# Inputs in the order of their use, and one program of gates, norm, projections and graph behind attention

**Trace summary.** How to read it: one execution, slowest core, us unless ns; L and a number is a source line. 1 busy time by engine, 2 the same in 40 slices (tenths; PEclk the granted TensorE clock), 3 DMA queues, 4 the chain that set the end, 5 groups by cost and what they waited for, 6 DMA issues and landing times. The chain is left out here.

```text
span 1419.2 us, 11276 instructions
## 1 busy us (share of the span) xinstructions
PE 1348.7 (95%) x3652; PEld 614.4 (43%) x3652; DVE 1017.8 (72%) x1216; ACT 954.7 (67%) x1048; POOL 46.6 (3%) x68
## 2 busy tenths in 40 slices
PE   6999999899999999999999999999979967999996
PEld 3544444355444444444444444444434343444442
DVE  2244333526699998999989999998748859466772
ACT  4455455317788988888898888988525545565563
POOL 0000000000010000100100101001000000000000
PEclk9899999999999999999999999999989978999998
DMA  9688888133324232233323324221071009888822
GB/s 364 246 274 278 279 273 294 68 107 136 128 96 156 90 136 102 105 134 109 143 89 124 129 89 163 89 89 60 0 303 45 30 4 366 304 304 305 298 80 61
DMA packets 55025, 228.81 MB, mean 161 GB/s; under 512 B 9976, under 2 KB 17336, under 8 KB 37432
## 3 DMA queue, kind: packets, MB, share of 16 engines
q1 hardware_dynamic: 52400, 225.55, 44.8%
q10 hardware_dynamic: 2568, 2.58, 0.5%
HBM read 223.82 MB, written 4.29 MB: 161 GB/s over the span
## 5 line engine op out<-in xcount | busy, mean ns | idle before, releaser
L1199 PE MATMUL t_y_ps<-mask,x_sb 128*128 128x512 f32 x1536 | 663.0, 592 | 0.3 <-DVE mask L1120 0.3
L1120 DVE TENSOR_TENSOR mask<-mask 128x1536 f32<-128x1536 f32 x256 | 450.3, 1760 | 2.0 <-ACT mask L1004 2.0
L1199 PEld LDWEIGHTS t_y_ps<-mask,x_sb 128*128 128x128 f32 x1536 | 290.1, 190 | 364.1 <-issue 342.9
L1004 ACT ACTIVATE mask<-mask,ones 128x1536 f32<-128x1536 f32 x256 | 399.7, 1562 | 0.0
L997 ACT ACTIVATE mask<-mask,pieces 128x512 f32<-128x512 f32 x352 | 241.3, 712 | 31.7 <-PE t_y_ps L1199 28.5
L380 PE MATMUL ns_ps<-pieces,x_sb 128*128 128x512 f32 x512 | 231.8, 607 | 11.0 <-DMA pieces<-in_adj_c 11.0
L1770 PE MATMUL p_ff_ps<-mask,p_g_all 128*128 128x512 f32 x512 | 223.7, 598 | 9.1 <-ACT mask L1709 9.1
L1106 DVE TENSOR_SCALAR mask<-mask,e_cols 128x512 f32<-128x512 f32 x416 | 189.0, 488 | 57.2 <-PE t_y_ps L1199 45.3
L380 PEld LDWEIGHTS ns_ps<-pieces,x_sb 128*128 128x128 f32 x512 | 96.7, 194 | 133.9 <-issue 131.9
L1770 PEld LDWEIGHTS p_ff_ps<-mask,p_g_all 128*128 128x128 f32 x512 | 97.6, 192 | 129.5 <-issue 120.3
L1709 ACT ACTIVATE mask<-mask 128x4096 f32<-128x4096 f32 x32 | 114.8, 3611 | 57.5 <-DVE mask L1666 57.5
(11 more groups left out here) (178 smaller groups left out, 631.9 us busy)
## 6 DMA issues: line engine op xcount, KB each, us to landing
pieces<-in_adj_c SPq DMA_DIRECT2D x64, 1024.0 KB, 5.0
mask<-in_adj_c SPq DMA_DIRECT2D x64, 1024.0 KB, 4.9
mask<-in_adj_t SPq DMA_DIRECT2D x32, 2048.0 KB, 8.6
mask<-scratch_shifts SPq DMA_DIRECT2D x8, 1536.0 KB, 8.1
mask<-in_x_t SPq DMA_DIRECT2D x1, 2048.0 KB, 16.5
scratch_ns_t<-ns_sb ACTq DMA_DIRECT2D x8, 256.0 KB, 5.8
p_g_x_t<-in_x_t SPq DMA_DIRECT2D x8, 256.0 KB, 2.8
p_g_ns_t<-scratch_ns_t SPq DMA_DIRECT2D x8, 256.0 KB, 3.2
```

Of the source, the lines that this page charges most:

```text
L1004: nc.scalar.activation(t, t, ACT.Exp, bias=ones[:, :], scale=-1.0).then_inc(exped, 1)
L1120: nc.vector.tensor_tensor(term(n), term(n), a, ALU.mult).then_inc(terms, 1)
L1199: mm = nc.tensor.matmul(y_ps[c % 2][h][:, :], x_sb[:, k, :], term(n)[:, h, :], start=k == 0, stop=k == NB - 1)
```

**Timings so far.**

| what | value |
|---|---|
| time, median of 3 runs | 1422.21 us (1421.19 to 1424.98) |
| the profiled execution's own time | 1421.86 us |
| its span in the profile | 1419.2 us |
| mean granted TensorE clock | 0.976 of full |
| busy: TensorE, VectorE, ScalarE, GpSimd | 1348.7, 1017.8, 954.7, 46.6 us |
| HBM read | 223.82 MB |
| attention's last matmul of `t_y_ps` starts | 1025.47 us |
| first gate matmul | 1040.15 us |
| graph matmuls, in 1185 to 1404 us | TensorE busy 219.00 us of 219.00 |
| last graph matmuls begin | 1404.19 us |
| last store of the output issued | 1412.60 us |

**Task.**

```python
# L0: signed graph attention (3 heads) and two GRU cells; adj serves as node and edge adjacency
node_support = (adj without its diagonal) @ x                       # "ns"
edge_output = gru(node_support, x, edge weights)
edge_support = mean over heads of softmax-attention @ (x @ gat_W)   # "es"
node_output = gru(edge_support, x, node weights)
x = layernorm(x + diag(adj) * (edge_output + node_output))

# gru(in, h): r = sigmoid(..), z = sigmoid(..), n = tanh(in_n + r * hid_n); (1 - z) * n + z * h

# L1: graph convolution with the filtered adjacency
filt = tanh(adj * adj) * (adj > 0)      # each row keeps its 350 largest: all, when fewer are nonzero
h2 = tanh(x @ W_proj + b_proj)
feat = relu(filt @ (h2 @ W_gcn) + b_gcn)
return layernorm(x + feat)
```

**Modification.**

- `piece_of` turns the order of the pieces in the last chunk too, so that the one with the diagonal comes first there. In the support block x goes out as five parts, each of the first four ahead of the piece that uses it; transposed x is loaded after piece 7, and the products with it come after piece 7, not 5.
- In the branch that runs here, the blocks of gates, norm and graph are gone. Their work is one program per engine (`tail_programs`), appended to attention's block. The gate weights are loaded at the start of that block; the buffers lie in the memory of the old ring and of the masks; the PSUM banks are attention's, so the two cells share four banks.
- The work of a chunk is staggered: in stage c, GRU cells of chunk c, first norm of c-1, transposition and projection of c-2, features of c-3. The root of the variance is made per chunk on GpSimd by a bit trick and three Newton steps (15 small instructions of 128x4), for the second norm the same on VectorE, on ScalarE for the last chunk.
- The graph convolution reads `adj_c` in the 1 MB pieces, in a ring of 11 that is filled as soon as attention has ended; the squares of the first 8 pieces and the tanh of six of them are put between the stages' instructions. The last chunk is worked on in two halves of 256 columns.

```diff
     c, g = divmod(n, NPIECE)
-    return (c, g) if c else (0, (g + 1) % NPIECE)
+    return c, (g + {0: 1, NCHUNK - 1: NCHUNK - 1}.get(c, 0)) % NPIECE
...
-X_FIRST, X_NEXT = slice(PIECE, 2 * PIECE), slice(2 * PIECE, 3 * PIECE)
-X_REST = (slice(3 * PIECE, NB), slice(0, PIECE))
-UV_AFTER = 5
+X_SINGLE = 4
+X_REST = (slice((X_SINGLE + 1) * PIECE, NB), slice(0, PIECE))
+UV_AFTER = NPIECE - 1
+MASKS_FIRST = UV_AFTER + 3
 LAST_EARLY = 4
...
         @block.sync
         def _(sp):
             x_rows = dram["x"].rearrange("(t p) f -> p t f", p=P)
-            for n, tiles in enumerate((X_FIRST, X_NEXT)):
+            for n in range(X_SINGLE):
+                tiles = slice((n + 1) * PIECE, (n + 2) * PIECE)
                 sp.dma_start(x_sb[:, tiles, :], x_rows[:, tiles, :]).then_inc(x_ready[n], 16)
                 load_piece(sp, dram, pieces, loaded, n)
             for tiles in X_REST:
-                sp.dma_start(x_sb[:, tiles, :], x_rows[:, tiles, :]).then_inc(x_ready[2], 16)
-            for n in range(2, RING):
+                sp.dma_start(x_sb[:, tiles, :], x_rows[:, tiles, :]).then_inc(x_ready[X_SINGLE], 16)
+            for n in range(X_SINGLE, RING):
                 load_piece(sp, dram, pieces, loaded, n)
-            sp.dma_start(x_t, dram["x_t"]).then_inc(x_t_ready, 16)
             for n in range(RING, NPIECES):
                 sp.wait_ge(masked, n - RING + 1)
                 sp.wait_ge(signed, n - RING + 1)
                 sp.wait_ge(ns_done, n - RING + 1)
                 load_piece(sp, dram, pieces, loaded, n)
+                if n == UV_AFTER:
...
-            for n in range(UV_AFTER):
+            for n in range(MASKS_FIRST):
                 make_mask(n)
-            dve.wait_ge(folded, 1)
-            nc.vector.tensor_copy(w6[:, :], w6_ps).then_inc(folded_out, 1)
-            make_mask(UV_AFTER)
+                if n == UV_AFTER - 2:
+                    dve.wait_ge(folded, 1)
+                    nc.vector.tensor_copy(w6[:, :], w6_ps).then_inc(folded_out, 1)
             dve.wait_ge(uv_done, 1)
             nc.vector.tensor_copy(uv[:, :, :], uv_ps[:, 0:NB * NUV].rearrange("p (t j) -> p t j", j=NUV)).then_inc(uv_out, 1)
             dve.wait_ge(uv_out, 1)
...
                 if k < NPART - 1:
                     nc.vector.tensor_tensor(uv[:, :, :], uv[:, :, :], part[k], ALU.subtract).then_inc(split, 1)
                     dve.wait_ge(split, 2 * k + 2)
-            for n in range(UV_AFTER + 1, NPIECES):
+            for n in range(MASKS_FIRST, NPIECES):
                 make_mask(n)
                 c, g = divmod(n, NPIECE)
                 if c and g == 4:
...
                 mm.then_inc(e_turned, 1)
             for n in range(UV_AFTER + 1):
-                if n < 2:
+                if n < X_SINGLE:
                     pe.wait_ge(x_ready[n], 16)
-                elif n == 2:
-                    pe.wait_ge(x_ready[2], 16 * len(X_REST))
+                elif n == X_SINGLE:
+                    pe.wait_ge(x_ready[X_SINGLE], 16 * len(X_REST))
                 ns_products(n)
-                if n == UV_AFTER - 2:
+                if n == UV_AFTER - 3:
                     pe.wait_ge(w_ready, 32)
...
+G_RING = 11
+G_AT = (G_RING + 1) * PW
+X1T_AT = G_RING * PW
+H2T_AT = X1T_AT + 2 * CW
+NEWTON = 3
+ROOT_STEPS = 3 + 3 * NEWTON
+ROOT_SEED = 1597463007.0
+POOL_STEPS = 3 + 4 * NEWTON
+ROOT_ON_ACT = NCHUNK - 1
+W_SLOT, IN_SLOT = 3, 4
+BUFFERS = ("edge_hid_n", "edge_r", "edge_z", "edge_n", "edge_cell", "both", "node_hid_n", "node_r",
+           "node_z", "node_n", "node_cell", "squares")
+BUFFER_SLOTS = (1, 2, 0)
+END_PARTS = [(c, 0, CHUNK) for c in range(NCHUNK - 1)] + [(NCHUNK - 1, q, q + CHUNK // 2) for q in range(0, CHUNK, CHUNK // 2)]
...
+def tail_programs(nc, sem, dram, keep, banks, m):
...
+    def piece(u):
+        return flat[:, u % G_RING * PW:(u % G_RING + 1) * PW]
+    def load_weights(sp):
+        for k in KINDS:
+            sp.dma_start(wih[k], dram[k + "_Wih_t"]).then_inc(w_loaded, 16)
+            sp.dma_start(whh[k], dram[k + "_Whh_t"]).then_inc(w_loaded, 16)
+        sp.dma_start(w_proj, dram["W_proj"]).then_inc(w_loaded, 16)
...
+    def load_in(sp, c):
+        sp.dma_start(x_t[c % 2], dram["x_t"][:, c * CW:(c + 1) * CW]).then_inc(in_loaded[c % 2], 16)
+        sp.dma_start(ns_t[c % 2], dram["ns_t"][:, c * CW:(c + 1) * CW]).then_inc(in_loaded[c % 2], 16)
...
+    def pool_tail(pool):
+        for c in range(NCHUNK):
+            at, (sums, t, v, out) = POOL_STEPS * c, (a[:, rows(c)] for a in (square_sums, newton, var, root))
+            pool.wait_ge(squared, CHUNK * (c + 1))
+            nc.gpsimd.tensor_scalar(t, sums, 1.0 / H, EPS, ALU.mult, ALU.add).then_inc(rooted, 1)
+            nc.gpsimd.tensor_scalar(v, sums, -0.5 / H, -0.5 * EPS, ALU.mult, ALU.add).then_inc(rooted, 1)
+            pool.wait_ge(rooted, at + 2)
+            nc.gpsimd.tensor_scalar(out.bitcast(I32), t.bitcast(I32), -0.5, ROOT_SEED, ALU.mult, ALU.add).then_inc(rooted, 1)
+            for j in range(NEWTON):
+                pool.wait_ge(rooted, at + 4 * j + 3)
+                nc.gpsimd.tensor_tensor(t, out, out, ALU.mult).then_inc(rooted, 1)
+                pool.wait_ge(rooted, at + 4 * j + 4)
+                nc.gpsimd.tensor_tensor(t, t, v, ALU.mult).then_inc(rooted, 1)
+                pool.wait_ge(rooted, at + 4 * j + 5)
+                nc.gpsimd.tensor_scalar(t, t, 1.5, None, ALU.add).then_inc(rooted, 1)
+                pool.wait_ge(rooted, at + 4 * j + 6)
+                nc.gpsimd.tensor_tensor(out, out, t, ALU.mult).then_inc(rooted, 1)
+    def sync_tail(sp):
+        def load_unit(u):
+            c, g = divmod(u, NPIECE)
+            sp.dma_start(piece(u).rearrange("p (k n) -> p k n", n=CW), dram["adj_c"][c, :, g * PIECE:(g + 1) * PIECE, :]
+                         ).then_inc(loaded[u % G_RING], 16)
+        for u in range(G_RING):
+            load_unit(u)
+        for c in range(2, NCHUNK):
+            sp.wait_ge(cells, c - 1)
+            load_in(sp, c)
+        for u in range(G_RING, NPIECES):
+            sp.wait_ge(products, u - G_RING + 1)
+            load_unit(u)
+        for i in range(len(END_PARTS)):
+            sp.wait_ge(finished, i + 1)
+            sp.dma_start(out_rows[:, part_rows(i), :], x1[:, part_rows(i), :]).then_inc(stored, 16)
+        sp.wait_ge(stored, 16 * len(END_PARTS))
...
+    def scalar_tail(act, es_take_out, es_out):
+        def read_hid(k, c):
+            if c:
+                act.wait_ge(cell_step[k], 3 * c)
+            act.wait_ge(gates_made[k], 4 * c + 1)
+            nc.scalar.activation(hid_n[k], gate_ps["hid_n"][:, :], ACT.Identity, bias=gate_bias[k]["hid_n"]).then_inc(gates_read[k], 1)
...
+        def make_n(k, c):
+            act.wait_ge(pre_step[k], 2 * (c + 1))
+            nc.scalar.activation(n[k], hid_n[k], ACT.Tanh, bias=gate_bias[k]["in_n"]).then_inc(n_made[k], 1)
+        def square_x(c):
+            act.wait_ge(centered, 3 * (c + 1))
+            for t in range(c * CHUNK, (c + 1) * CHUNK):
+                if t:
+                    act.wait_ge(squared, t)
+                nc.scalar.activation(squares[:, t % CHUNK, :], x1[:, t, :], ACT.Square, accum_out=square_sums[:, t:t + 1]).then_inc(squared, 1)
...
+        def copy_g(c):
+            act.wait_ge(multiplied, c + 1)
+            nc.scalar.copy(g_all[:, rows(c), :].rearrange("p r f -> p (r f)"), g_ps[:, :]).then_inc(copied, 1)
+        def tanh(u):
+            act.wait_ge(squared_a, u + 1)
+            nc.scalar.activation(piece(u), piece(u), ACT.Tanh).then_inc(filtered, 1)
...
+        for c in range(NCHUNK):
+            read_hid("edge", c)
+            read_r("edge", c)
+            if c == 0:
+                es_take_out(NCHUNK - 1)
+            read_z("edge", c)
+            if c >= 2:
+                tanh(c - 2)
+            make_n("edge", c)
+            read_hid("node", c)
+            read_r("node", c)
+            if c >= 1:
+                square_x(c - 1)
+            if c >= 2:
+                copy_x(c - 2)
+            read_z("node", c)
+            make_n("node", c)
+            if c >= 3:
+                copy_g(c - 3)
+            if c >= 2:
+                make_h2(c - 2)
+        copy_g(NCHUNK - 3)
+        copy_x(NCHUNK - 2)
+        tanh(NCHUNK - 2)
+        square_x(NCHUNK - 1)
+        make_h2(NCHUNK - 2)
+        tanh(NCHUNK - 1)
+        copy_x(NCHUNK - 1)
+        copy_g(NCHUNK - 2)
+        tanh(NCHUNK)
+        make_h2(NCHUNK - 1)
+        tanh(NCHUNK + 1)
+        copy_g(NCHUNK - 1)
+        for u in range(NCHUNK + 2, NPIECES):
+            tanh(u)
+            c, g = divmod(u, NPIECE)
+            if c and g == 2:
+                relu(c - 1)
+            if c and g == 4:
+                square_y(c - 1)
+        for i in range(NCHUNK - 1, len(END_PARTS)):
+            relu(i)
+            square_y(i)
+            if i >= ROOT_ON_ACT:
+                act.wait_ge(var_made, i - ROOT_ON_ACT + 1)
```

(184 more changed lines are left out.)

173 lines of the change are left out of this document (added).

**Effect.** Change in run time: -1.5%.

| | before | after |
|---|---|---|
| median, the two timed side by side | 1421.70 us (1420.05 to 1424.98, 4 runs) | 1400.07 us (1399.59 to 1400.26, 4 runs) |
| ratio, 95% interval | | 0.9847 (0.9829 to 0.9865) |
| span in the profile | 1419.2 us | 1398.3 us |
| mean granted TensorE clock | 0.976 | 0.981 |
| busy TensorE, VectorE, ScalarE, GpSimd | 1348.7, 1017.8, 954.7, 46.6 us | 1349.2, 1027.8, 960.9, 88.6 us |

The change makes the kernel 21.6 us faster. TensorE's work is the same to half a microsecond; what went is waiting.

A forecast was written before the change was run, and what follows sets the result against it. VectorE was to pace the gate stages, TensorE never being the only limit before the graph. Savings of 20 us there, 2.5 at the end and 4.4 at the front gave 27: 1422 - 27 = 1395 us, between 1378 and 1417.

The forecast's parts named there:

- The mechanism that carries most of the gain: Between attention and graph: TensorE never the only limit for about 160 us; graph's 219 us begin in effect 17 us earlier.
- The pace of the stages: Gate stages: VectorE's 11.9 us a chunk plus scaling and half a square, 14.8 us, taken as 15.5 for GpSimd's late root.
- The prediction's rival: Gate stages: GpSimd's 15 instructions cost 1.03 us each, VectorE waits about 9 us a stage, 1467 us; slower given 0.08.
- The full queue: Inputs of chunk 2 behind 11 MB of adj: 35 us of loading against two stages' 31, about 5 us more.
- The front: Kernel's start: loading in order of use removes a 3.4 us wait and about 1 us later on, 4.4 us less.
- The split last chunk: End behind the last matmul: work on half a chunk, 2.5 us less.
- the 20 us: Attention's end to the graph's end: graph in effect 17 us earlier, with overlap some 20 us saved.
- overlap: Last stage's VectorE work: its overlap raises the saving from 17 to some 20 us.
- The eight stages with the wait for inputs: Behind attention: 3 us, then eight stages at 124 us, then 5 us for the full queue.
- the 10 us of small work: Behind the stages: last chunk's norm, transposition and projection mostly covered by two graph pieces; about 10 us stay.

**Why the time fell, and where the prediction missed.**

The prediction said 1395 us, 27 us below before; measured were 1400.07 us, 21.6 below. The mechanism that carries most of the gain was right. One step failed, one wait was not foreseen, and some of what lies between came out near because errors cancelled.

**The main cause of the gain** is that the transposition, projection and features of a chunk run inside the gate stages of later chunks. VectorE sets the pace of these stages: it was 11.9 us a chunk before and is 15.2 us with the extra scaling and squares, while TensorE has the room for norm and projection below it. With this stagger undone, and fused program, early weights and prefetched adj kept, the kernel took 1415.9 us, 0.9953 of the kernel before (0.9940 to 0.9966), against 0.9847: 15 of the 21.6 us. In the kernel with the stagger undone the same work stands by itself for 26 us between the last stage and the graph. In 7.3 of them TensorE waits for ScalarE, and the first four graph pieces no longer run in between; a better serial order was not run, so 15 us is the worth against this form. With the last chunk's squares also ahead of it on ScalarE, all of the gain was gone (1.0011 of before).

**The early start.** Gate weights are loaded during attention, and no block border lies in between; TensorE was busy for all of the 23 us behind attention. With the weights loaded only after attention the kernel took 1404.96 us: 4.9 us more by the medians, 4.0 by the ratios to the kernel before. The waiting that came back was larger, 7.5 us, but the wait for the third stage's inputs fell from 7.5 to 3.4 us in exchange.

**The pace of the stages** was put at 15.5 us and is 15.2 from the fourth stage on. The first two took 23.6 us together and not 31: the first has no scaling and no square, and TensorE was busy in both without a gap. The reading was right that VectorE's chain is the limit and GpSimd comes a little late: VectorE waits 1.23 us for the root in each of these stages. The prediction's rival, a stage of over 24 us because GpSimd's 15 instructions cost 1.03 us each like its clearing of the diagonal, did not come true: an instruction of 128x4 takes 0.20 us when VectorE does not hold it up, 0.65 to 0.71 us when it does.

**The full queue** was put at 5 us. TensorE waited 7.47 us for the inputs of chunk 2, which lay in the queue behind 11 MB of adj, moved at 393 GB/s from 1024 to 1056 us. With four pieces in front instead of eleven the wait was gone and the kernel took 1393.98 us: the term is 6.1 us by the medians, 5.4 by the ratios (0.9809 against 0.9847). The size was in part luck. It was the difference of 35 us of loading and 31 us of two stages; measured were 31 us of loading, at 393 GB/s instead of the 329 taken, and 23.6 us of stages. That the inputs come late although they are small and wanted first agrees with the Trainium skill, "DMA: Bandwidth & Descriptors", section "Queues, rings and completion order": on each DMA engine the descriptors of a ring are consumed in ring order.

**The front is the step that failed.** The prediction took the 3.4 us wait for the third piece, and 1 us more, as gain: 4.4 us. The wait did go (TensorE's waiting for loads after its start fell from 4.5 to 1.2 us). What the prediction left out is what the moved work had covered. The products with transposed x were moved behind the eighth piece, and with that the two pieces of matmuls that had covered VectorE's split of their result moved in front of them. TensorE now waits 2.26 us for the split. The rest went in a slower stretch, which is there in either order: the 16 instructions behind the wait take 9.53 us, where 7.13 us are taken at full clock, and before 32 took 15.44 us, where about 14 are. The granted clock from 36 to 72 us was 0.86 before, 0.81 after, and 0.76 to 0.86 in the other profiles with the same front. With loading and products put back as they were, the kernel took 1400.90 us, 0.9842 of before (0.9822 to 0.9861) against 0.9847: nothing that can be measured, where 4.4 us were predicted. In a kernel with the wait for the split moved to where its result is used, the 2.26 us went. Of the 1.9 us that the part up to the end of attention did gain in the profiles, 1.7 are from something the prediction did not count, the piece with the diagonal first in the last chunk of the support block: TensorE's wait for the last masks fell from 4.23 to 2.56 us. This is read from the traces; no run has that order put back.

**The split last chunk** was counted as a gain of 2.5 us behind the last matmul, and the part behind it is 2.8 us shorter. Its other side was missed. In the first half a piece keeps TensorE busy for only about 1.8 us (256 columns), and on ScalarE the squares for the norm of the chunk before stand ahead of the sixth piece's tanh. These squares wait for VectorE, so ScalarE stands still for 2.61 us although the piece is ready, and TensorE waits 2.51 us for it. The 24 matmuls behind the wait take 7.13 us, where the 24 first ones took 5.34; the granted clock from 1366 to 1374 us was 0.79. In this profile that is 4.3 us together (in two others the 24 took 5.6 us), which the 2.8 us do not make up for. This is read from the trace; no kernel without the split, or with the tanh ahead of the squares, was run.

**The sum.** The prediction had 20 us for the stretch from attention to the end of the graph, 4.4 for the front and 2.5 for the end; the two profiles differ there by 16.2, 1.9 and 2.8 us. Of the 20 us, 3 were put down to overlap without a working. The eight stages with the wait for inputs were put at 3 + 124 + 5 = 132 us and took 125.5, to 1149.6 us; the 10 us of small work behind them held (23.8 us, of which the four graph pieces are 13.7). So the stages gave more than was counted, and the wait in the last chunk took most of that back. That 1395 came within 5 us is partly luck.

**What to carry to other kernels.**

Where a stage is paced by one engine, serial work of another engine from a later phase can be run inside it; measure the pace first, since the worth is the later phase's own time less what it adds to the pacing engine. When work is moved forward to close a gap, look at what it covered where it stood. And queue small inputs that are wanted soon ahead of bulk prefetch, in portions: here that was worth 5 to 6 us of 1400. Look also at what stands behind an instruction that waits: here ScalarE stood still for 2.6 us in front of squares that were not ready, with a tanh behind them that was.

**What the runs showed of the hardware.**

GpSimd's small instructions wait for VectorE by the kind of VectorE's instruction. In the kernel after the change, GpSimd:

```profile
1084.64 0.20 POOL L956 TENSOR_TENSOR h_newton<-h_root 128x4 f32<-128x4 f32 x1
...
1085.78 0.71 POOL L956 TENSOR_TENSOR h_newton<-h_root 128x4 f32<-128x4 f32 x1
1086.57 0.65 POOL L958 TENSOR_TENSOR h_newton<-h_newton,h_var 128x4 f32<-128x4 f32 x1
```

and VectorE at the same time:

```profile
1084.26 0.69 DVE L1097 SCALAR_TENSOR_TENSOR pieces<-pieces,rows_ps 128x512 f32<-128x512 f32 x1
1085.74 0.69 DVE L1104 TENSOR_TENSOR pieces<-pieces 128x512 f32<-128x512 f32 x1 [0.79 <-ACT pieces L1000]
1086.46 0.69 DVE L1106 SCALAR_TENSOR_TENSOR pieces<-pieces 128x512 f32<-128x512 f32 x1
```

Under the instruction at 1084.26, whose second tensor (`rows_ps`) lies in PSUM, GpSimd takes 0.20 us. Under those at 1085.74 and 1086.46, both tensors in SBUF, it takes 0.71 and 0.65 us, and each ends within 0.1 us of VectorE's instruction. Under a square of 2.29 us with the same tensor in SBUF as both inputs it took 2.12 us. The Trainium skill, "SBUF — State Buffer", section "Who interferes with whom", says that a VectorE instruction with two SBUF inputs contends with a GpSimd instruction that reads SBUF, and that one with at most one does not, outside what it calls the 2-port perf modes. The traces agree, with 0.65 to 0.71 and 2.12 us beside two SBUF inputs and 0.20 us beside one. So a chain of small GpSimd instructions is not shortened by covering it with a long VectorE instruction of this kind: putting the square ahead of the scaling took the stage from 15.23 to 14.96 us only, where 14.0 were expected.
